# Output products of two hard-routed trees: from fp32 to three fp32r products of high and low parts, two chunks behind

**Profiler page.** The page is one execution under the profiler, slowest core; times in us unless marked ns, Lnnn a source line. Parts: engine busy times, 40 slices in busy tenths (PEclk is TensorE's granted clock), DMA queues, the critical chain, the costliest instruction groups (busy, mean ns, idle before and its releaser), DMA issues.

```text
span 647.0 us, 9287 instructions
## 1 busy us (share of the span) xinstructions
PE 583.4 (90%) x3248; PEld 404.4 (63%) x3248; DVE 413.0 (64%) x993; ACT 319.0 (49%) x506; POOL 117.0 (18%) x94
## 2 busy tenths in 40 slices
PE   9686999999978989889898989888899997999997
PEld 4474687888853746555554646455568885455597
DVE  4899436577578485667757585766755567543363
ACT  4073234344435565656657565755644343444441
POOL 1310241324000111114120311101112272100000
PEclk9989899999989999999999999999999999999998
DMA  4124704800005010010101010010000000000001
GB/s 108 53 60 105 204 2 114 179 20 0 1 7 157 0 48 3 5 46 1 49 0 49 0 49 0 16 33 0 1 2 0 1 1 0 0 1 1 1 2 32
DMA packets 43897, 21.85 MB, mean 34 GB/s; under 512 B 14656, under 2 KB 40971, under 8 KB 43862
## 3 DMA queue, kind: packets, MB, share of 16 engines
q1 hardware_dynamic: 43862, 21.40, 12.6%
HBM read 20.79 MB, written 0.52 MB: 33 GB/s over the span
## 4 chain that ended last, share of the span: by engine, by line
PE 67%; DVE 21%; ACT 5%; issue 5%; POOL 2%; DVEq 0%; ACTq 0%; POOLq 0%
PE ps L1614 9%; PE ps L1632 9%; PE ps L1708 8%; PE ps L1714 6%; PE ps L1838 5%; PE ps L1856 4%; PE ps L1669 3%; PE ps L1686 3%; PE ps L1364 2%; PE ps L1862 2%; DVE stat L883 2%; PE ps L1694 2%; DVE yt L877 2%; POOL rstd L521 2%; ACT cf L607 2%
## 5 line engine op out<-in xcount | busy, mean ns | idle before, releaser
L702 ACT ACTIVATE zr<-ps 128x512 fp32r<-128x512 f32 x96 | 57.5, 599 | 81.2 <-PE ps L1614 77.6
L521 POOL TENSOR_TENSOR rstd<-mv,minus_half 128x4 f32<-128x4 f32 x34 | 47.9, 1408 | 271.0 <-DVE mv L890 271.0
L1137 DVE SCALAR_TENSOR_TENSOR zr<-ps,zr 128x512 fp32r<-128x512 f32 x96 | 64.6, 689 | 49.6 <-ACT zr L702 49.1
L1714 PEld LDWEIGHTS ps<-wl,z 128*128 128x128 f32 x512 | 64.0, 192 | 17.5 <-ACT z L772 8.7
L1708 PE MATMUL ps<-cf,wl 128*128 128x512 f32 x128 | 65.3, 612 | 7.0 <-ACT cf L607 7.0
L1714 PE MATMUL ps<-wl,z 128*128 128x128 f32 x512 | 68.4, 276 | 0.0
L877 DVE TENSOR_TENSOR yt<-ps,z 128x512 f32<-128x512 f32 x32 | 22.1, 691 | 68.7 <-ACT z L777 41.0
L1335 DVE SCALAR_TENSOR_TENSOR z<-z,kc 128x512 f32<-128x512 f32 x48 | 34.5, 750 | 39.0 <-ACT z L831 37.3
L831 ACT ACTIVATE z<-ps,cols 128x512 f32<-128x512 f32 x48 | 32.9, 688 | 48.1 <-PE ps L1838 48.0
L1364 PE MATMUL ps<-filler 128*128 128x512 bf16 x217 | 54.8, 393 | 0.9 <-POOL filler L510 0.9
L772 ACT ACTIVATE z<-ps,vl 128x512 f32<-128x512 f32 x64 | 43.1, 687 | 24.0 <-PE ps L1708 23.9
(11 more groups left out here) (260 smaller groups left out, 1094.1 us busy)
## 6 DMA issues: line engine op xcount, KB each, us to landing
wl<-in_L_attn_W SPq DMA_DIRECT2D x16, 256.0 KB
big<-in_L_cond_weight SPq DMA_DIRECT2D x32, 64.0 KB, 1.8
arena<-in_L_cond_expert_wi SPq DMA_DIRECT2D x1, 1024.0 KB, 6.4
arena<-in_L_cond_expert_wo SPq DMA_DIRECT2D x4, 256.0 KB, 7.7
big<-in_L_ffn_q_w SPq DMA_DIRECT2D x2, 512.0 KB, 5.3
big<-in_L_ffn_k_w SPq DMA_DIRECT2D x2, 512.0 KB, 7.5
tree_v<-in_L_ffn_v_w SPq DMA_DIRECT2D x2, 512.0 KB, 7.0
arena<-in_L_cond_share_wi SPq DMA_DIRECT2D x1, 768.0 KB, 6.8
```

The costliest lines, as they stand in the source:

```text
L521: nc.gpsimd.tensor_tensor(rstd[:, half, :], mv[:, half, :, 1], minus_half[:, :], ALU.pow).then_inc(S_["rstd"], 1)
L702: nc.scalar.activation(hidden_part(h, n, 0), ps[h][:, n % 2, :], ACT.Relu).then_inc(S_[k + "_hi"], 1)
L1137: V.scalar_tensor_tensor(hidden_part(h, n, 1), ps[h][:, n % 2, :], 0.0, hidden_part(h, n, 0), ALU.max, ALU.subtract).then_inc(S_[k + "_lo" ...
L1714: ins = T.matmul(ps[h][:, 2, tok(h, i)], z(h, c)[:, tok(h, i)], wl[s][:, 4 * D + FF + c * D:4 * D + FF + (c + 1) * D], start=False, stop=( ...
```

**Starting point.**

| what | value |
|---|---|
| median of 3 runs | 647.52 us (647.44 to 648.12) |
| profiled execution: its own time, and its span | 648.9 us, 647.0 us |
| granted TensorE clock, mean | 0.989 |
| PE busy over the span | 583.4 us (90%) |
| VectorE, ScalarE, GpSimd busy | 413.0, 319.0, 117.0 us |
| hidden products, `leaf_hidden` | L1838 |
| output products, trees 0 and 1, and their bias products | L1856, L1858 |
| output products, tree 2 | L1862 |
| ReLU on ScalarE, mask on VectorE | L831, L1335 |
| GpSimd, split of one tree's first weights (1024 columns) | copy 1.04 us, subtraction 2.40 us |

**Reference program.**

```python
xf = x.reshape(-1, D)                                   # 1024 tokens x 128
for _ in range(DEPTH):                                  # 4 decisions pick one of 16 leaves
    score = einsum('nd,nd->n', xf, node_w[cur]) + node_b[cur]
    cur = 2 * cur + 1 + (score >= 0)
sel = one_hot(cur - N_NODES, 16)
hidden_all = relu(einsum('nd,ldh->lnh', xf, w1) + b1)   # 16 leaves x 64
hidden = hidden_all * sel.T[:, :, None]                 # only the chosen leaf is kept
out = einsum('nlh,lho->no', hidden, w2) + sel @ b2
# q, k, v = three such trees; then softmax(q k^T / sqrt(128)) v
```

**Change tried.** For trees 0 and 1, each output product becomes three fp32r products: high x high, high x low, low x high. GpSimd splits the second weights of these trees too, behind all other weight splits, and the splits of the first weights are moved between those of the stage before. After each mask ScalarE copies the masked chunk to fp32r (the high part), and VectorE subtracts it (the low part). Output products run two chunks behind the hidden ones in place of one, for all three trees; leaf numbers of trees 1 and 2 are made at steps 3 and 5. The bias products of these trees stay in fp32, and tree 2's output products are as before.

```diff
+SPLIT = (TREES - 1) * LFC
+NUMBERED = {0: 0, 3: 1, 5: 2}
...
+        def tree_out_part(t, part):
+            n = LFC * P
+            if part == 0:
+                return arena_r[:, 1 + t].rearrange("p a n -> p (a n)")
+            return big_r[:, (2 * t + 1) * n:(2 * t + 2) * n]
+
+        def leaf_part(h, n, part):
+            return Z_R[h][:, 4 + n % 3 if part else (7, 11, 15)[n % 3] - 4, :]
...
+            def split_tree_out(t):
+                pool.wait_ge(S_["g_acc"], Order(LAG["g"], L2S + TYPES).net(1 + t, 1))
+                split(w_tree(t)[:, 1].rearrange("p c n -> p (c n)"), lambda part: tree_out_part(t, part), "h_w")
...
-            split_weights("g", L2S + TYPES, range(len(EARLY_SPLIT), L2S + TYPES))
-            pool.wait_ge(S_["ld_h"], 16 * 2 * TREES)
-            for t in range(TREES):
-                split(w_tree(t)[:, 0].rearrange("p c n -> p (c n)"), lambda part: tree_part(t, part), "h_w")
+            split_weights("g", L2S + TYPES, (2,))
+            split_tree(0)
+            split_tree(1)
+            split_weights("g", L2S + TYPES, (3,))
+            split_tree(2)
+            split_weights("g", L2S + TYPES, (4,))
+            for t in range(TREES - 1):
+                split_tree_out(t)
             for h in HALVES:
                 pool.wait_ge(S_["g_out"], h + 1)
                 split(cf[:, h], lambda part: (xn_r, xf_r)[part][:, h], "h_xl")
...
+            def high(n, h):                                   # ScalarE
+                if 0 <= n < SPLIT:
+                    act.wait_ge(S_["h_mask"], 2 * n + h + 1)
+                    copy(leaf_part(h, n, 0), z(h, 8 + n % 3), "h_hi")
...
                     nc.scalar.activation(z(h, 4 + n % 3), ps[h][:, n % 2, :], ACT.Relu,
                                          bias=cols[:, R_LEAF + n:R_LEAF + n + 1]).then_inc(S_["h_relu"], 1)
-                if n < TREES:
-                    leaf_number(n)
-                if n % LFC == 1 and t > 0 or n == TREES * LFC - 1:
+                    if n == 0 and h == 1:
+                        leaf_number(0)
+                    if h == 0:
+                        high(n - 1, 1)
+                    else:
+                        high(n, 0)
+                if n in NUMBERED and n > 0:
+                    leaf_number(NUMBERED[n])
+                if n % LFC == 2 and t > 0 or n == TREES * LFC - 1:
...
+            def low(n, h):                                    # VectorE
+                if 0 <= n < SPLIT:
+                    dve.wait_ge(S_["h_hi"], 2 * n + h + 1)
+                    V.tensor_tensor(leaf_part(h, n, 1), z(h, 8 + n % 3), leaf_part(h, n, 0), ALU.subtract
+                                    ).then_inc(S_["h_lo"], 1)
...
                                            ALU.is_equal, ALU.mult).then_inc(S_["h_mask"], 1)
+                    if h == 0:
+                        low(n - 1, 1)
+                    else:
+                        low(n, 0)
...
             def leaf_output(n):                               # TensorE
+                if c == 0 and t < 2:
+                    pe.wait_ge(S_["h_w"], TREES + t + 1)
...
-                    pe.wait_ge(S_["h_mask"], 2 * n + h + 1)
+                    if n < SPLIT:
+                        pe.wait_ge(S_["h_lo"], 2 * n + h + 1)
+                    else:
+                        pe.wait_ge(S_["h_mask"], 2 * n + h + 1)
                     hm = z(h, 8 + n % 3)
                     if t < 2:
-                        ins = T.matmul(bank, w_tree(t)[:, 1, c, :], hm, start=(c == 0), stop=False)
+                        for m, (a, b) in enumerate(CROSS):
+                            ins = T.matmul(bank, tree_out_part(t, a)[:, c * P:(c + 1) * P], leaf_part(h, n, b),
+                                           start=(c == 0 and m == 0), stop=False)
...
-            for n in range(TREES * LFC + 1):
+            for n in range(TREES * LFC + 2):
                 if n < TREES * LFC:
                     leaf_hidden(n)
-                if n < TREES:
-                    leaf_number(n)
-                if n >= 1:
-                    leaf_output(n - 1)
+                if n in NUMBERED:
+                    leaf_number(NUMBERED[n])
+                if n >= 2:
+                    leaf_output(n - 2)
```

More of the change, by code:

```diff
@@ L44 @@
 LFC = LEAVES * LEAFW // P
-SCORED = (TREES - 1) * LFC + 3
+SPLIT = (TREES - 1) * LFC
+SCORED = SPLIT + 3
+NUMBERED = {0: 0, 3: 1, 5: 2}
 EPS_COND = 1e-5
@@ L297, in network @@
         S_ = Sems()
-        names = """ld_rb p_rb p_pool p_own ld_const ld_ids ld_x ld_rows0 ld_rows ld_a1 ld_a ld_b ld_cat ld_c ld_d ld_gv ld_e ld_f0 ld_f1 ld_g ld_h st_out
+        names = """ld_rb p_rb p_pool p_own ld_const ld_ids ld_x ld_rows0 ld_rows ld_a1 ld_a ld_b ld_cat ld_d ld_gv ld_e ld_f0 ld_f1 ld_g ld_h st_out
             dve k_mem p_mm p_mmc p_keyb p_hot
@@ L307, in network @@
             g_xl g_w g_hid g_hi g_lo g_acc g_accc g_accd g_gx g_p1 g_p1c g_p2 g_p2c g_sum g_g1 g_g1c g_g2 g_gw g_gl g_ge g_out
-            ld_n h_w h_xl h_sc h_dec h_cnt h_stc h_stb h_lb h_lbc h_hid h_relu h_mask h_acc h_accc h_s h_sub h_exp h_pt h_o h_fin"""
+            ld_n h_w h_xl h_sc h_dec h_cnt h_stc h_stb h_lb h_lbc h_hid h_relu h_mask h_hi h_lo h_acc h_accc h_s h_sub h_exp h_pt h_o h_fin"""
         for n in names.split():
@@ L429, in _ @@
             load(token_bias[:, :], row("L0_attn_bo").to_broadcast([P, D]), "ld_b")
-            load(cat_bias[:, :], I["L0_cond2_bias"], "ld_c")
+            load(cat_bias[:, :], I["L0_cond2_bias"], "ld_a")
             for n, name in enumerate(("bo", "b2")):
@@ L548, in split, with split_tree @@
                 nc.gpsimd.tensor_tensor(part(1), whole, part(0), ALU.subtract).then_inc(S_[sem], 1)
+            def split_tree(t):
+                if t == 0:
+                    pool.wait_ge(S_["ld_h"], 16 * 2 * TREES)
+                if t == TREES - 1:
+                    pool.wait_ge(S_["g_acc"], Order(LAG["g"], L2S + TYPES).net(0, 1))
+                split(w_tree(t)[:, 0].rearrange("p c n -> p (c n)"), lambda part: tree_part(t, part), "h_w")
+            def split_tree_out(t):
+                pool.wait_ge(S_["g_acc"], Order(LAG["g"], L2S + TYPES).net(1 + t, 1))
+                split(w_tree(t)[:, 1].rearrange("p c n -> p (c n)"), lambda part: tree_out_part(t, part), "h_w")
             def split_weights(k, n_ffns, ffns):
@@ L1396, in _ @@
             pe.wait_ge(S_["p_hot"], 4)
-            pe.wait_ge(S_["ld_a"], 16 * 5)
-            pe.wait_ge(S_["ld_c"], 16)
+            pe.wait_ge(S_["ld_a"], 16 * 6)
             pe.wait_ge(S_["a_relu"], 5)
```

**Outcome.** Change in run time: -0.69%.

| | before | after |
|---|---|---|
| median (6 runs each) | 647.48 us (646.08 to 649.2) | 643.77 us (641.03 to 644.27) |
| ratio, 95% interval | | 0.9931 (0.9905 to 0.9956) |
| span of the profiled execution, mean granted clock | 647.0 us, 0.989 | 639.2 us, 0.992 |
| trees, the stretch of 19 hidden and 16 output chunks | 61.2 us | 56.2 us |

What follows compares the result with a forecast made beforehand. TensorE alone was taken to set the time in the trees: 647.5 - 5.4 (products) + 0.9 (start) + 0.2 (VectorE) = 643.2 us. The range was 642.0 to 645.3 us, with faster at 0.88.

Steps and rivals of the forecast that it cites:

- TensorE alone sets the end in the trees: In the trees, the chain of waits runs between TensorE's hidden and output products; other engines wait; 3.10 us a step before.
- 5.4 us less for the products: Trees 0 and 1: six fp32r output products take 1.38 us, not 1.72; 0.34 us less in each of 16 steps.
- 0.9 us of idle TensorE at the start: At the first output, ReLU, mask, copy and subtraction in a row leave TensorE idle for about 0.9 us.
- 0.2 us lost as VectorE stands level with TensorE at 2.75 us: In trees 0 and 1, VectorE's step of about 2.75 us against TensorE's 2.76 was taken to lose 0.2 us.
- GpSimd's added splits fit: GpSimd's two added splits fit in its 7.00 us idle before the tokens; moved ones in the stage before's longer waits.
- The way to the other side: Trees 0 and 1: VectorE and ScalarE not back to back, step 3.2 us, end about 650 us; slower 0.04.

**Why the forecast of 643.2 us held, and which terms were off.**

The main cause: TensorE sets the time in the trees, and an output product of 128 x 512 is cheaper as three fp32r products than as one in fp32. In fp32 it is two matmul records, spaced 0.43 us, together 0.86 us; three fp32r products at 0.227 us are 0.68 us. A step of two output and two hidden products went from 3.10 to 2.72 us, TensorE's stretch of trees 0 and 1 (19 hidden and 16 output chunks) from 61.2 to 56.2 us, and the whole from 647.48 to 643.77 us in the medians. With fp32 products put back, and the lag of two chunks and the new order of GpSimd's splits kept, the kernel took 647.52 us, as before the change, with the stretch at 61.2 us. The Trainium skill states in "FP8 and Floating Point Precision", section "TensorE Precision Notes", that true fp32 makes four passes through the array; the trace agrees roughly, with 0.86 / 0.227 = 3.8 times an fp32r product.

- **TensorE alone sets the end in the trees.** This held before and after: after the first chunk no output product waits. In the changed kernel it held because the output products run two chunks behind the hidden ones, which the forecast doesn't name as a condition: with one chunk of lag, as in the kernel before, TensorE waited 11.5 us for the subtractions, a step was 3.90 us, and the kernel took 657.71 us.
- **5.4 us less for the products**, 0.34 us in each of 16 steps. Right in kind, a little too small. The new output products took 1.36 us a step, not 1.38, and the hidden ones between them fell from 1.38 to 1.36 as well: 16 x (3.10 - 2.72) = 6.1 us.
- **0.9 us of idle TensorE at the start.** This held. The last hidden product of chunk 2 began at 557.75 us, so at a spacing of 0.23 the chunk was done at 557.98, and chunk 3 began at 560.26; between them lies output work of 1.36 us, so 0.92 us were lost to the first ReLU, mask, copy and subtraction in a row.
- **0.2 us lost as VectorE stands level with TensorE at 2.75 us.** This term was mis-sized: nothing was lost. Alternating masks and subtractions follow each other every 0.63 us, though one alone is 0.75 or 0.68, so VectorE's step is 2.53 us. This was seen where TensorE's step was made shorter than VectorE's: with two products of three, which leaves the low part of the second weights out of the result, the masks of tree 0 came every 1.26 us and the kernel took 638.14 us. So 0.19 us of each step are free on VectorE. ScalarE's new copies took 0.63 us each, not 0.598, without effect: from 563 to 603 us it still waited 5.7 us for TensorE.
- **GpSimd's added splits fit.** They did, with 10.44 us of idle time left before the tokens. What the forecast did not see is that idle time is not all: with the added splits, but the order of the kernel before for the others, the splits ran beside VectorE's last operations of the stage before, two of them took 1.34 and 1.43 us in place of 0.68 and 0.69, and TensorE, which waits for these operations, went on 1.4 us later. That the new order gains this in the median was not resolved (643.51 against 643.77 us).
- **The way to the other side**, VectorE and ScalarE holding each other up so that a step takes 3.2 us, did not come: from 563 to 603 us VectorE's subtractions waited for nothing and its masks 4.6 us in all, nearly always for a ReLU, while ScalarE waited for TensorE.

The sum of the terms was 4.3 us. The stretch shows 5.0, the medians 3.7, and the interval of the ratio runs from about 2.8 to 6.2 us, which holds all three. What separates 3.7 from 5.0 was not isolated, but the granted clock can make such a difference: spans of the changed kernel were 639.2 us at a mean of 0.992 and 642.5 at 0.987. At like clock the two kernels lie further apart than their medians: 641.5 us against 645.6 to 646.8 at 0.989, and 639.2 against 644.4 to 645.1 at 0.992, so 4.1 to 5.9 us, with the stretch's 5.0 among them. Half of the changed kernel's six runs had a clock of 0.987. So it is in part luck that its median lies within 0.6 us of the forecast: what the change itself gained was underrated by some 0.7 us.

**What to carry to other kernels.**

Where TensorE is the serial bottleneck, price a product by the spacing of its records in the chain, and compare one fp32 product of 128 x 512 (0.86 us here) with three fp32r products of high and low parts (0.68 us); the difference counts only if the other engines can make the parts within the step. Give a longer way between two products of a chunk a longer lag: the same products cost 14 us more with one chunk of lag than with two (657.71 us in one run, 643.77 in the median). Price the other engines' added work by the spacing of operations that follow each other, not by the length of one.

**What the runs showed of the hardware.**

VectorE operations with two operands in SBUF took about twice as long beside a subtraction on GpSimd. With the added splits, and the others in the order of the kernel before, three of them took 1.34, 1.43 and 1.60 us in place of 0.69. Two with an operand in PSUM that began during such a subtraction, at 538.08 and 538.68 us, took 0.69 and 0.68. The end tells more than the length. One that began at 535.24 us ended at 536.58, 0.55 us after GpSimd's subtraction (533.55 to 536.03); one that began at 539.39 ended at 540.82, 0.54 us after the next one (537.57 to 540.28); one that began at 542.19 ended at 543.79, 0.55 us after a third (541.98 to 543.24). The Trainium skill, "SBUF — State Buffer", section "SBUF: two separate sides", has the port pair shared by these two engines as an exclusive lock, held for a whole instruction, by which the other waits; these ends agree with that, as all three come at the same distance behind the subtraction, however long it still had to run.

The granted clock fell in different places in different executions. In the changed kernel it was 0.56 from 543.0 to 549.5 us, after 3.35 us in which TensorE waited for VectorE; in the kernel before, a wait of 3.3 us at the same place left it at 1.00, and it fell to 0.53 in the last products, after 4.00 us busy of 4.00. Near the lower level of 1.2 GHz these 16 products took 3.54 us in place of 2.00. With two products of three it fell in the middle of the trees, to 0.58 from 580.33 to 584.41 us, after 6.33 us busy of 6.33. Why it fell in one execution and not in another was not shown.
